# Small VectorE operations of a block of attention rows, placed in other steps of the loop

**Profiler page.** How to read it: one execution, slowest core, us unless ns; L and a number is a source line. 1 busy time by engine, 2 the same in 40 slices (tenths; PEclk the granted TensorE clock), 3 DMA queues, 4 the chain that set the end, 5 groups by cost and what they waited for, 6 DMA issues and landing times.

```text
span 1281.4 us, 22251 instructions
## 1 busy us (share of the span) xinstructions
PE 1206.6 (94%) x8479; PEld 546.9 (43%) x8480; DVE 868.9 (68%) x1190; ACT 425.7 (33%) x576; POOL 309.8 (24%) x220
## 2 busy tenths in 40 slices
PE   6978888899998999999999999999999999999997
PEld 2333333323343334344445454454332555555553
DVE  7576666534334555562378874658999799889897
ACT  2445555522133122212301003144551453434332
POOL 2011010000010234363555654554563000000000
PEclk9989999999999999999999999999999899999999
DMA  8568886498698888835122212113222665565562
GB/s 304 223 199 281 284 272 211 160 404 307 228 378 278 305 276 274 284 51 167 2 40 45 38 15 68 2 2 44 33 38 54 240 219 198 177 211 176 183 204 81
DMA packets 64411, 222.77 MB, mean 174 GB/s; under 512 B 31224, under 2 KB 36088, under 8 KB 48358
## 3 DMA queue, kind: packets, MB, share of 16 engines
q1 hardware_dynamic: 34792, 156.40, 35.5%
q0 software_dynamic: 25184, 53.10, 16.3%
q10 hardware_dynamic: 4350, 12.07, 2.7%
HBM read 198.94 MB, written 59.94 MB: 202 GB/s over the span
## 4 chain that ended last, share of the span: by engine, by line
PE 72%; DVE 10%; issue 9%; DMA 6%; ACT 1%; DVEq 1%; ACTq 1%; SPq 0%
PE PS L1783 24%; PE PS L1732 10%; PE PS L1662 9%; PE PS L2028 5%; PE PS L2015 4%; PE PS L1598 4%; DVE R L1132 4%; PE PS L1616 3%; PE PS L2048 2%; PE PS L1897 2%; PE PS L1652 2%; PE PS L2076 2%; DVE R L1167 2%; DMA W<-w_d 2%; DMA w_d<-W 1%
## 5 line engine op out<-in xcount | busy, mean ns | idle before, releaser
L773 POOL DMA_INDIRECT bias_d<-R x160 | 272.1, 1700 | 335.1 <-DMA bias_d<-R 224.7
L1783 PE MATMUL PS<-R 128*128 128x512 f16 x1300 | 297.9, 381 | 0.0
L1783 PEld LDWEIGHTS PS<-R 128*128 128x128 f16 x1300 | 120.5, 98 | 181.0 <-issue 50.2
L1662 PE MATMUL PS<-R,XX 125*128 125x512 f16 (+2 forms) x612 | 130.6, 346 | 26.3 <-DVE R L887 17.5
L1559 ACT ACTIVATE R<-PS 128x1024 f32<-128x1024 f32 (+1 forms) x100 | 100.5, 1005 | 150.6 <-PE PS L2015 150.5
L1167 DVE SCALAR_TENSOR_TENSOR R<-R,W 128x1024 f32<-128x1024 f32 (+1 forms) x68 | 134.6, 1990 | 9.8 <-ACT R L1559 8.3
L1732 PE MATMUL PS<-W,XX 128*128 128x512 f16 x600 | 134.4, 382 | 4.4 <-DVE R L970 2.7
L887 DVE TENSOR_SCALAR R<-W,R 125x1250 f16<-125x1250 f16 x160 | 89.5, 605 | 47.0 <-PE PS L1662 43.6
L1132 DVE CUSTOM_DVE_ANT_0 R<-PS,R 128x1250 f16<-128x1250 f32 x80 | 116.8, 1460 | 5.5 <-PE PS L1951 2.9
L2028 PE MATMUL PS<-R 128*32 128x256 f32 (+1 forms) x1600 | 105.7, 382 | 5.3 <-DVE R L1167 4.4
L2015 PE MATMUL PS<-R 128*128 128x256 f16 (+3 forms) x800 | 105.8, 274 | 1.5 <-DVE R L1132 1.1
(11 more groups left out here) (226 smaller groups left out, 1378.4 us busy)
## 6 DMA issues: line engine op xcount, KB each, us to landing
bias_d<-bias_d POOLq DMA_DIRECT2D x39, 1280.0 KB, 11.3
R<-in_basis_s SPq DMA_DIRECT2D x32, 1024.0 KB, 6.7
W<-in_basis_s SPq DMA_DIRECT2D x28, 1024.0 KB, 6.2
W<-bias_d SPq DMA_DIRECT2D x27, 1024.0 KB, 4.9
R<-bias_d SPq DMA_DIRECT2D x13, 1024.0 KB, 5.0
R<-key_d SPq DMA_DIRECT2D x20, 500.0 KB, 3.7
R<-R SPq DMA_DIRECT2D x120, 80.0 KB, 5.9
W<-bias_d SPq DMA_DIRECT2D x7, 904.0 KB, 4.5
```

The source lines that it names most:

```text
L773: pool.indirect_dma_start(bias_d, bass.IndirectOffsetOnAxis(ap=idx[:, c:c + 1], axis=0), attr[:, c, :], None, bounds_check=DUMP + GC * P - ...
L1662: ins = T.matmul(mm_out(3 * (j % 2) + b, p1 - p0), own[0:EC, bass.ds(c, 1), :, :].rearrange("p c m w -> p (c m w)"), hots(p0, p1), start=f ...
L1783: ins = T.matmul(mm_out(SUM_BANK(s, i), D), lhs, rhs, start=n == 0, stop=n == len(terms) - 1)
```

**Starting point.**

| | us |
|---|---|
| median of 3 runs | 1279.24 |
| the profiled execution, its own time | 1283.44 |
| its span in the profile | 1281.4 |
| TensorE busy | 1206.6 (94%) |
| VectorE busy | 868.9 (68%) |
| ScalarE busy | 425.7 (33%) |
| GpSimd busy | 309.8 (24%) |
| busy from 1104.5 to 1126.5 us (22.0 us, the first steps of a block): TensorE, VectorE | 21.46, 21.21 |
| busy from 1126.5 to 1160.0 us (33.5 us, the rest of the block): TensorE, VectorE | 33.44, 28.02 |
| start of the reciprocals that follow the loop | 1263.89 |

**Reference program.**

```python
q = (x @ Wq + bq).reshape(n, H, DK)
k = (x @ Wk + bk).reshape(n, H, DK)
v = (x @ Wv + bv).reshape(n, H, DK)
logits = jnp.einsum('ehd,ehd->eh', q[rows] * scale, k[cols]) + att_bias
row_max = jax.ops.segment_max(logits, rows, num_segments=n)
p = jnp.exp(logits - row_max[rows])
denom = jax.ops.segment_sum(p, rows, num_segments=n)
att = p / denom[rows]
y = jax.ops.segment_sum(att[:, :, None] * v[cols], rows, num_segments=n)
out = y.reshape(n, H * DK) @ Wo + bo
...
x = _layernorm(x + out)
```

**Modification.** The steps at which a block's small operations come are renumbered: on VectorE the four reciprocals stand at steps 1, 3, 6, 8 instead of 1, 2, 4, 5, the products (`divided`) at 4 and 9 instead of 3 and 6, the low halves at 7 and 12 instead of 7 and 10, the residuals at 15 and 19 instead of 14 and 18. On ScalarE the second high half moves from step 9 to 11, on TensorE the projections from steps 12 and 16 to 13 and 17. No operation is added, taken out or resized.

```diff
@@ VectorE, the loop over steps
                 if rb and m == 0:
                     denominators(rb - 1)
-                if rb and m in (1, 2, 4, 5):
-                    half = (m - 1) % 3
-                    inverted(rb - 1, m // 4, half)
-                if rb and m in (3, 6):
-                    divided(rb - 1, m // 6)
-                if rb and m in (7, 10):
-                    y_low(rb - 1, m // 10)
+                if rb and m in (1, 3, 6, 8):
+                    inverted(rb - 1, m // 6, m in (3, 8))
+                if rb and m in (4, 9):
+                    divided(rb - 1, m // 9)
+                if rb and m in (7, 12):
+                    y_low(rb - 1, m // 12)
                 if rb == 0 and m in (9, 12, 15, 18):
                     wo_low(m // 3 - 3)
-                if rb and m in (14, 18):
-                    residual(2 * (rb - 1) + (m == 18))
+                if rb and m in (15, 19):
+                    residual(2 * (rb - 1) + (m == 19))
                 if n == STEPS - 2:
                     last_denominators(0)
@@ ScalarE
-                if rb and m in (6, 9):
-                    y_high(rb - 1, m // 9)
+                if rb and m in (6, 11):
+                    y_high(rb - 1, m // 11)
@@ TensorE
-                if rb and m in (12, 16):
-                    projected(2 * (rb - 1) + (m == 16))
+                if rb and m in (13, 17):
+                    projected(2 * (rb - 1) + (m == 17))
```

**Predicted.** TensorE was taken to set the attention loop's pace, 2.43 us a step undisturbed. From 1279.2 us, four blocks giving back 0.8 us each (3.2 us), with at most 0.1 us at the end, led to 1276.0 us, between 1272.8 and 1279.4.

**After the run.** About level: a run takes 0.36% less time than it did.

The changed kernel takes 1276.78 us (median of 20 runs), the kernel before 1281.76 us (20 runs beside them): ratio 0.9964, with a 95% interval of 0.9949 to 0.9979. That is 0.36% faster, in microseconds 4.6 (2.7 to 6.5); the two medians lie 5.0 us apart. The profiled execution's span is 1273.3 us where it was 1281.4 us. Of these 8.1 us, 4.1 lie ahead of the first instruction that the change moves, in instructions that are the same in both kernels; they are told of further down.

A forecast was written before the change was run, and what follows sets the result against it.

The forecast's parts named there:

- VectorE's lateness: Attention loop: VectorE falls behind under closely placed small operations until TensorE waits, losing 1.0 us in each of four blocks.
- What would be left: Steps 9 and 10 of a block: lateness passes the bound by 0.1 to 0.2 us; a block loses about 0.2.
- Four times the same gain: Attention loop: each of four blocks gives back 0.8 us, 3.2 us together.
- The later projections: Loop's projections, moved later: they cost nothing; the second low half is ready some 2 us before its projection.
- The end: After the loop: final reciprocals begin near 1263.8 instead of 1263.89 us, at most 0.1 us gained.
- The rival: Tail and blocks: residual delays final chain, projections wait about 1 us per block, 1281.6 us; slower by over 0.5%: 0.02.

**Why the prediction was right.**

The change gains because the small operations of VectorE, spread over more steps, no longer make it so late that TensorE waits: that is 3.3 of the 3.99 us by which the traces of the two kernels differ from the first reading of the denominators in the loop to the end. A block, below, is the stretch from one such reading to the next; the last stretch goes from the fourth reading to the end.

Forecast was a gain of 3.2 us from the loop and at most 0.1 us at the end, 1276.0 us in all. The ratio's interval, 2.7 to 6.5 us, holds that sum. The loop gave what was forecast and the end eight times its figure. That the measured 1276.78 us lies so near to 1276.0 is in part chance: the forecast counted from 1279.24 us, the median of three runs, while the kernel before took 1281.76 us over twenty, and the medians came out 5.0 us apart, more than the traces put on the change.

**VectorE's lateness is what stretches the steps: right, and the main cause of the gain.** In a step without small operations VectorE is busy for 2.04 of TensorE's 2.43 us, and in the worst steps of the kernel before, with a reciprocal beside the multiplication, TensorE's pitch was 2.73. With no reciprocals in the loop of the kernel before, which leaves out the division of four blocks, a block took 54.40 instead of 55.40 us and no step was stretched. With the reciprocals and products alone put back into their old steps, the changed kernel's block was at 55.44 us again; with the small operations spread alone, at the old places of projections and residuals, it was 54.62 us. Over four blocks the spreading alone saved 3.32 us from the first reading of the denominators to the end, against 3.2 forecast.

**What would be left: right in place and size, by prices that were off either way.** The forecast had VectorE's lateness pass what TensorE tolerates, 1.6 us, at steps 9 and 10 alone, with 0.1 to 0.2 us lost. The trace after has a pitch of 2.55 us at these two steps and 2.43 before them, and the block is 0.24 us above the one without reciprocals. The 1.6 us are seen in a step that nothing delays: the multiplication ends at 1144.04 us, the weighted product that reads it starts at 1145.68; at step 9, where TensorE waits, only 0.06 us lie between them. But for VectorE, from one multiplication's start to the next, a step with a reciprocal was counted with 2.73 us and takes 2.83 in the new order (it took 2.73 only where the step before it had a reciprocal too); a plain step was counted with 2.04 and takes 1.9 to 2.0 while VectorE is behind. From the multiplication of step 1 to that of step 9 the forecast's prices add up to 20.0 us, and the trace has 20.16.

**Four times the same gain: right in the sum.** The fourth block is narrower (226 rows), and there the reciprocals cost 1.34 us before, not 1.0: with none of them in the loop, the last projection of the loop came 40.21 us behind the reading instead of 41.55. With the small operations spread alone it came 40.74 us behind it, so that 0.5 us stayed where 0.2 was forecast. The difference is again 0.8 us.

**The later projections cost nothing and bring nothing per block: right.** With projections and residuals later alone a block took 55.42 us, as before. The second low half, forecast to be ready some 2 us before its projection, was ready 4.2 us before it (1130.29 and 1134.49 us).

**The end: the mis-sized term.** The forecast took the start of the reciprocals that follow the loop as the measure, and got 1263.8 instead of 1263.89 us, at most 0.1 us. With projections and residuals later alone the last stretch was 0.77 us shorter. Two things were missed. Those reciprocals started 47.63 us behind the fourth reading of the denominators in that run and 47.95 before, 0.32 us earlier and not 0.1. And they weren't all that the final projections waited for. Before, VectorE's product behind them ended at 1266.12 us; TensorE was done with its last denominators at 1266.15, had its bias still to make, and started the final projections at 1266.68, 50.74 us behind the reading. With the last scores moved ahead of the loop's last projection, TensorE has all of that behind it before VectorE's product ends: in the changed kernel it is done by 1258.0 us and starts the final projections at 1258.53, 0.06 us behind the product's end. With projections and residuals later alone the final ones start 49.89 us behind the reading, 0.85 earlier than before: 0.32 by VectorE, and another half a microsecond from TensorE's own chain, which a look at VectorE's start could not show.

**The rival.** The way to a slower kernel was a residual that delays the final chain in full and projections that wait for a late low half. The residual does stand in the chain after, but what stood there before was longer: from the end of the loop's last projection to the reciprocals there are 1.57 us after, and 3.71 us for scores, exponential and multiplication with the small operations spread alone. The projection itself ends 1.8 us later behind the reading, and the difference is the 0.3 us above. No projection waited.

**What to carry to other kernels.**

- Where an engine off the bottleneck has small slack per step (here 0.4 us of 2.43) and the order of work lets it be late by a fixed amount (here 1.6 us), small operations cost nothing until the lateness passes that amount; from there on the bottleneck goes at the late engine's pace (here 2.73 us in the worst steps). Carry the lateness through the steps by hand, and put plain steps between the large ones. The operations' sum over the block doesn't tell: it is the same here in both kernels.
- At the end of a loop, find the last instruction that several chains meet in (here the final projections), and compare all of the chains by when it starts. Moving a filler behind the last critical input, here the projection behind the last scores, shortens the chain although the filler itself comes later.
- Measure a change of 0.3% by stretches between fixed instructions of two traces, where blocks of the same order agreed here within 0.05 us, beside the timed ratio, whose interval is wider than the parts.

**What the runs showed of the hardware that had not been expected.**

**The same instructions ahead of the loop took up to 6 us more or less.** In the six traces the first reading of the denominators starts at 1049.86, 1045.75, 1043.68, 1045.64, 1048.41 and 1049.24 us, although the order of work up to there is the same in all. Between the kernel before and the changed one nearly all of it has arisen by 425 us: VectorE's instruction that starts at 425.54 us before starts 3.85 us earlier after, and so does the one at 978.47 us. From 100 to 500 us the DMA engines are 75 to 86% busy, and from 600 to 900 us, where nothing is added, 20 to 24%; that is no proof that transfers are what varies. This is why single times and spans can't rank these variants: the kernel without reciprocals has the shortest part behind that point (227.09 us) and a span of 1275.5 us, longer than the 1271.9 us of the one with spreading alone. With spreading alone the medians lie 7.5 us apart and the two traced runs 9.5, of which the part behind that point has 3.3 and the part ahead of it 6.2. Whether what the timed runs have beyond 3.3 us is chance or a real effect on the earlier stages was not tried.

**VectorE's operations were recorded a little longer when spread, at no cost.** Groups of VectorE after, from 1043 us on (busy us, mean ns):

```profile
L1167 DVE SCALAR_TENSOR_TENSOR R<-R,W 128x1024 f32<-128x1024 f32 x40 | 81.6, 2061 | 3.5 <-ACT R L1558 3.5
...
L1194 DVE RECIPROCAL R<-R 128x128 f32<-128x128 f32 x18 | 17.4, 965 | 0.0
...
L1202 DVE TENSOR_TENSOR XX<-XX,R 128x512 f32<-128x512 f32 x8 | 5.7, 715 | 0.0
```

In the trace before they were 2030, 950 and 690 ns. But the time from one start to the next stayed: 0.86 us from a reciprocal to the multiplication behind it (1107.89 to 1108.75 before, 1120.29 to 1121.15 after), 0.60 us from a product to the multiplication behind it, 1.86 and 1.87 us from a multiplication between a reciprocal and a product to that product. So the extra 1 to 4% of length is not paid; what causes it was not tried.

**A profiled instruction is longer than the pitch it costs.** 2.03 and 0.95 us make 2.98, and their pitch is 2.73 where reciprocals follow each other. In the trace after a multiplication that ends at 1123.16 us is followed by a product that starts at 1123.01, 0.15 us ahead of that end. The Trainium skill, Perfetto Trace Analysis, section Optimizing Scalar/DVE Operations, says that part of the profiled latency, the write acknowledgement, overlaps with the next instruction; this trace agrees, with 0.15 us here.

**A short reciprocal costs more than a long multiplication.** In the trace before, a reciprocal of 128 elements a row is recorded with 950 ns, one of 98 with 706 and one of 8 with 195, while a product of 512 elements takes 690. From start to next start it is 0.86 us for the reciprocal of 128 elements and 0.60 for the product of 512.
